# A two-layer perceiver block: front of the kernel reordered, first residual by batch, key tiles moved, query rotation moved to GpSimd

### What is the reference?

```python
# step 1: attention flow over the context (q = ctx, c = layernorm(x))
s = (c @ w_c + b_c)[:, :, None] + (q @ w_q + b_q)[:, None, :] + cq      # cq uses w_cq
c2q = softmax(s, axis=2) @ q
q2c = softmax(max(s, axis=2), axis=1) @ c
x = x + concat([c, c2q, c * c2q, c * q2c]) @ W_l.T + b_l
# step 2: sparse attention, 128 keys, the 32 best by index score are kept
h = layernorm(x); Q, K, V = split(h @ w_qkv.T + b_qkv); Q, K = rope(Q), rope(K)
index = sum_heads(relu(iq @ ik.T) * iw)
x = x + softmax(Q @ K.T / sqrt(128) + (0 where index in top 32 else -inf)) @ V @ w_o.T + b_o
# step 3: FFN with gelu.  step 4: 16-head attention over the 2048 context rows:
#         K = ctx @ Wk.T + bk, V = ctx @ Wv.T + bv
# step 5: 16-head self-attention.  step 6: routed FFN
```

### What does the change do?

- Step 1: `weigh` holds the context block in TensorE and streams the turned probabilities, so its result is already [feature, query]; the transposes of c2q go, and the division by the softmax sum moves into the residual addition. Each batch's part is projected and added by itself, and the norm of batch 0 is begun before batch 1 is ready. The first turned block goes to ScalarE before `probs0(1)`, and one `scores0` tile goes behind the first `turn_p`.
- Key tiles: three (`keys(0)` to `keys(2)`) stay ahead of step 1's residual, where there were five; the VectorE split of tiles 2 to 5 goes behind the norm, and tiles 6 and 7 are split by ScalarE and GpSimd alone.
- Step 2: index queries, index keys and index scores are computed ahead of Q and K; Q is rotated by GpSimd (ScalarE adds the bias), as K was; V and `with_bias(1)` are computed behind the top-32 selection.
- Values: `values(0)` is computed after the logits, 1 and 2 around the norm of step 3, 3 to 7 around that of step 4; the number of `awake` matmuls falls.

```diff
 # TensorE
+mm(bank(2 + b)[:, 0:128], ctxN[:, b, 4 * j + c, :],
+   PT0[:, b, 512 * j + 128 * c:512 * j + 128 * c + 128], ...)
-mm(bank(2 + b)[:, 0:128], PT0[...], ctxN[:, b, 4 * j + c, :], ...)
...
+for j in range(3): scores0(1, j)
+turn_p(0); scores0(1, 3); turn_p(1); weigh(0); turn_p(2)
 pe.wait_ge(sem("rowmax"), 1)
+weigh(1); turn_p(3); weigh(2); turn_p(4); weigh(3)
+turn_p(5); weigh(4)
 (q2c)
+turn_p(6); keys(0); weigh(5); project_c2q(0); turn_p(7); keys(1)
+for b in range(B): project_x(b)
+weigh(6); weigh(7); keys(2); project_c2q(1)
+keys(3); keys(4); ln_turn_of(1, 0, ...); ln_turn_of(1, 1, ...); keys(5)
 (iq, ik)
+(iw); query_key(0, 0); (index scores); query_key(0, 1); query_key(1, 0); query_key(1, 1)
+keys(6); keys(7); (V); (logits); values(0)
-awake(10, to=2, cols=256)
...
+values(1); (mask flag); values(2); awake(2, cols=256)
-awake(9, cols=256)
 ln_turn(2)
...
-values(7); awake(8)
+for i in range(3, 6): values(i)
 ln_turn(3)
 (queries of step 4)
-awake(10, to=6)
+for i in range(6, 8): values(i)
+awake(2, to=6)
 # VectorE
+link(v.scalar_tensor_tensor(X[1][:, 0, :], bank(5)[:, 256:384], rden0[:, 0:1], XB[0][:, 0, :], ALU.mult, ALU.add))
+product(1)
+ln_stats_of(1, 0)
+v.scalar_tensor_tensor(X[1][:, 1, :], bank(2)[:, 256:384], rden0[:, 1:2], XB[0][:, 1, :], ALU.mult, ALU.add)
+ln_stats_of(1, 1); ln_apply_of(1, 0); ln_apply_of(1, 1)
+for i in range(2, K_RES): key_rest(i)      # K_RES = 6
-rotate(qr, ...); (V); key_rest(7)
 # ScalarE
+key_hi(5); (relu); for i in (0, 1): (bias of q or k); key_hi(6 + i); key_full(6 + i)
+(Pm); key_mid(6); (PmT); key_mid(7); (aT)
 # GpSimd
+for i, (dst, ta, tb) in enumerate(((qr, t1, t2), (kr, t3, t4))): (two multiplications and an addition)
+pool.tensor_tensor(kfull[...], kfull[...], kparts[:, b, 0, ...], ALU.subtract)   # tiles 6, 7
```

More of the change, by code:

```diff
@@ L28 @@
 STEPS = 4 * UNITS
-V_BANK = (1, 0, 0, 1, 0, 1, 0, 1)
+V_BANK = (2, 0, 2, 0, 1, 0, 1, 0)
+K_BANK = (6, 7, 6, 7, 0, 1, 0, 1)
+K_RES = 6
+ON_ACT = (0, 3, 5, 7)
+LN_AT = (0, 1, 3, 4, 5, 7)
 S_FILL = 14
@@ L163, in build @@
         after_keys = P0[:, 0, 0:1024]
-        c2q = after_keys[:, 0:256].rearrange("p (b d) -> p b d", b=B)
+        kfull = P0[:, 1, 0:1024].rearrange("p (i k) -> p i k", i=2)
         c2qT, x3T, x4T = (after_keys[:, 256 * i:256 * (i + 1)] for i in range(1, 4))
@@ L263, in ring_ps, with ln_count, turned_count @@
             return bank(RING_BANK[RING_SLOT[kind, i] % 3])
-        def ln_count(i, b):
-            return 4 + B * (i - 4) + b + 1
+        def ln_count(i, b=0):
+            return LN_AT[i] + b + 1
+        def turned_count(n, act):
+            return len([m for m in range(n + 1) if (m in ON_ACT) == act])
         def s4_half(j):
@@ L386, in key_lo @@
                                    ALU.subtract).then_inc(sem("k_lo"), 1)
[L388 to L391, removed]
+            key_lo(0)
+            key_lo(1)
+            ln_power_of(1, 0)
+            ln_power_of(1, 1)
+            for i in range(2, K_RES):
                 key_lo(i)
             pool.wait_ge(sem("ld_cst"), 16)
[L395 to L401, removed]
+            for i, (dst, ta, tb) in enumerate(((qr, t1, t2), (kr, t3, t4))):
+                for j, (t, tab) in enumerate(((ta, "cos"), (tb, "sin"))):
+                    pool.wait_ge(sem("qk_b"), 2 * i + j + 1)
+                    pool.tensor_tensor(t.rearrange("p (b s) -> p b s", b=B), t.rearrange("p (b s) -> p b s", b=B),
+                                       w("cst", tab).unsqueeze(1).to_broadcast([128, B, S]), ALU.mult).then_inc(
+                        sem("qk_turn"), 1)
+                pool.wait_ge(sem("qk_turn"), 2 * i + 2)
+                pool.tensor_tensor(dst, ta, tb, ALU.add).then_inc(sem("qk_rotated"), 1)
+            for i in range(K_RES, 8):
+                b, k = i // 4, (i % 4) * 512
+                pool.wait_ge(sem("k_full"), i - K_RES + 1)
+                pool.tensor_tensor(kfull[:, i - K_RES, :], kfull[:, i - K_RES, :], kparts[:, b, 0, k:k + 512],
+                                   ALU.subtract).then_inc(sem("k_rest"), 1)
+            for i in range(K_RES, 8):
+                b, k = i // 4, (i % 4) * 512
+                pool.wait_ge(sem("k_mid_act"), i - K_RES + 1)
+                pool.tensor_tensor(kparts[:, b, 2, k:k + 512], kfull[:, i - K_RES, :], kparts[:, b, 1, k:k + 512],
+                                   ALU.subtract).then_inc(sem("k_lo"), 1)
             ln_power(2)
+            ln_power(3)
             for b in range(B):
@@ L493, in probs0, with turned0, c2q_turned @@
                                accum_out=den0[:, b:b + 1]).then_inc(sem("probs"), 1)
[L495 to L497 removed]
+            def turned0(n):
+                b, j = n // 4, n % 4
+                act.wait_ge(sem("pT_ps"), n + 1)
+                act.activation(PT0[:, b, 512 * j:512 * (j + 1)], bank(n % 2), ACT.Copy).then_inc(sem("pT_act"), 1)
+            def c2q_turned(b):
+                act.wait_ge(sem("c2q_ps"), b + 1)
+                act.activation(c2qT[:, 128 * b:128 * b + 128], bank(2 + b)[:, 0:128], ACT.Copy).then_inc(sem("c2q"), 1)
             probs0(0)
+            turned0(0)
             probs0(1)
[L501 to L503 removed]
             act.wait_ge(sem("rm_max"), 1)
@@ L518, in _ @@
                                scale=q2c[:, b:b + 1]).then_inc(sem("x4T"), 1)
[L519 to L522, removed]
+            act.wait_ge(sem("ld_wB"), 16)
+            key_hi(0)
+            turned0(7)
+            key_hi(1)
+            c2q_turned(1)
+            for i in range(2, 5):
                 key_hi(i)
@@ L557, in _ @@
                                accum_out=den1[:, b:b + 1]).then_inc(sem("probs"), 1)
+            key_mid(K_RES)
+            act.wait_ge(sem("turn_ps"), 1)
+            act.activation(PmT, bank(0)[:, 0:256], ACT.Copy).then_inc(sem("turned"), 1)
+            key_mid(K_RES + 1)
             act.wait_ge(sem("turn_ps"), 2)
-            act.activation(PmT, bank(0)[:, 0:256], ACT.Copy).then_inc(sem("turned"), 1)
-            act.wait_ge(sem("turn_ps"), 3)
             act.activation(aT, bank(1)[:, 0:256], ACT.Copy).then_inc(sem("turned"), 1)
             act.preload_act_table(ACT.Gelu_apprx_tanh)
+            for i in range(3):
+                value_out(i)
             ln_turned(2, bank(4)[:, 0:256])
@@ L576, in _ @@
             act.preload_act_table(ACT.Exp)
-            value_out(7)
+            for i in range(3, 6):
+                value_out(i)
             ln_turned(3, bank(4)[:, 0:256])
@@ L583, in _ @@
                 sem("q3_hi"), 1)
+            for i in range(6, 8):
+                value_out(i)
             def query_stack(g):
@@ L770, in row_max, with turned, product @@
                 v.tensor_reduce(mx0[:, b:b + 1], pm0[:, b, :], AX.X, ALU.max, negate=True).then_inc(sem("mx0"), 1)
-            def turned(b, j):
-                v.wait_ge(sem("pT_ps"), 4 * b + j + 1)
-                v.tensor_copy(PT0[:, b, 512 * j:512 * (j + 1)], bank(0)).then_inc(sem("pT_dve"), 1)
+            def turned(n):
+                b, j = n // 4, n % 4
+                v.wait_ge(sem("pT_ps"), n + 1)
+                v.tensor_copy(PT0[:, b, 512 * j:512 * (j + 1)], bank(n % 2)).then_inc(sem("pT_dve"), 1)
+            def product(b):
+                q = slice(128 * b, 128 * b + 128)
+                v.wait_ge(sem("c2q"), b + 1)
+                v.tensor_tensor(x3T[:, q], hT[0][:, q], c2qT[:, q], ALU.mult).then_inc(sem("x3T"), 1)
             for j in range(4):
@@ L790, in _ @@
             v.tensor_tensor(rowmax[:, :], cwc[:, :], mx0[:, :], ALU.subtract).then_inc(sem("rowmax"), 1)
-            turned(0, 0)
-            with_bias(0, "b_l")
[L793 to L798, removed]
+            turned(1)
+            turned(2)
@@ L799, in _ @@
+            v.wait_ge(sem("rm_ps"), 1)
+            link(v.tensor_copy(rmT[:, :], bank(3)[0:B, 256:384]))
+            v.tensor_reduce(rsm[:, 0:1], rmT[:, :], AX.X, ALU.max, negate=True).then_inc(sem("rm_max"), 1)
+            with_bias(0, "b_l")
             v.wait_ge(sem("erow"), 1)
             v.reciprocal(rsm[:, 2:3], rsm[:, 1:2]).then_inc(sem("erow_sum"), 1)
-            key_rest(1)
-            key_rest(2)
-            turned(1, 0)
+            turned(4)
+            v.wait_ge(sem("probs"), 2)
@@ L804, in _ @@
+            link(v.reciprocal(rden0[:, :], den0[:, :]))
             v.wait_ge(sem("batt_ps"), 1)
             v.tensor_copy(batt[:, :], bank(4)[:, 128:128 + B]).then_inc(sem("batt"), 1)
[L806 to L813, removed]
@@ L815, in _ @@
-            c2q_out(0)
+            product(0)
             v.wait_ge(sem("q2c_ps"), 1)
             v.tensor_copy(q2c[:, :], bank(5)[:, 0:B]).then_inc(sem("q2c"), 1)
[L818 to L821, removed]
+            turned(6)
+            v.wait_ge(sem("ld_wB"), 16)
+            key_rest(0)
+            key_rest(1)
             v.wait_ge(sem("xb"), 1)
+            v.wait_ge(sem("part0_ps"), 2)
@@ L829, in _ @@
             v.wait_ge(sem("x_ready"), 1)
[L830 to L836, removed]
```

(217 more changed lines are left out.)

114 lines of the change are left out of this document (56 added, 58 removed).

### Where does the old version spend its time?

The page is one execution under the profiler, slowest core; times in us unless marked ns, Lnnn a source line. Parts: engine busy times, 40 slices in busy tenths (PEclk is TensorE's granted clock), DMA queues, the critical chain, the costliest instruction groups (busy, mean ns, idle before and its releaser), DMA issues.

```text
span 209.9 us, 4811 instructions
## 1 busy us (share of the span) xinstructions
PE 190.1 (91%) x1884; PEld 119.9 (57%) x1888; DVE 148.6 (71%) x356; ACT 124.7 (59%) x206; POOL 40.4 (19%) x113
## 2 busy tenths in 40 slices
PE   4998999898889999899999999999999999978983
PEld 4656697688557443455555555555556456435553
DVE  2376745779755469989999999999998134675561
ACT  2036443555515232788888998888889943235440
POOL 5000531606030201111111111111112014910200
PEclk9999999999999999999999999999999999999999
DMA  5999999202688840007061615100000000000001
GB/s 121 387 329 322 410 410 402 86 0 60 241 172 150 155 136 11 3 0 151 6 137 16 130 23 119 37 3 0 3 3 2 3 0 0 0 3 0 3 0 28
DMA packets 6607, 21.32 MB, mean 102 GB/s; under 512 B 1196, under 2 KB 2220, under 8 KB 5548
## 3 DMA queue, kind: packets, MB, share of 16 engines
q1 hardware_dynamic: 6008, 19.98, 33.7%
q10 hardware_dynamic: 576, 1.02, 1.4%
HBM read 17.72 MB, written 3.28 MB: 100 GB/s over the span
## 4 chain that ended last, share of the span: by engine, by line
PE 69%; DVE 14%; issue 9%; POOL 3%; ACT 2%; DMA 1%; DVEq 0%; POOLq 0%; ACTq 0%
PE psum L1139 64%; DVE pmx L974 8%; PE psum L1187 1%; POOL kparts L385 1%; DMA x<-in_x 1%; DVE kparts L758 1%; PE psum L1145 1%; POOL rstd L365 1%; POOL PT L397 1%; DVE h L727 1%; DVE kres L751 1%; DVE ctxT L1033 1%; PE psum L1651 1%; PE psum L1520 0%; ACT PT L639 0%
## 5 line engine op out<-in xcount | busy, mean ns | idle before, releaser
L974 DVE TENSOR_REDUCE pmx<-psum 128x1 f32<-128x512 f32 x128 | 80.7, 683 | 7.6 <-PE psum L1139 7.4
L619 ACT ACTIVATE PT<-psum 128x1024 f32<-128x1024 f32 x64 | 64.0, 1025 | 6.5 <-PE psum L1139 4.1
L1139 PE MATMUL psum<-kst,qs 51*128 51x512 bf16 x128 | 40.7, 383 | 5.0 <-DVE pmx L974 4.8
L1139 PE MATMUL psum<-qs,kst 51*128 51x128 bf16 x512 | 38.5, 218 | 0.1
L1139 PE MATMUL psum<-PT,vext 128*32 128x256 f32 x512 | 38.0, 388 | 0.0
L1139 PEld LDWEIGHTS psum<-qs,kst 51*128 51x128 bf16 x512 | 26.3, 94 | 2.0 <-ACT PT L619 1.0
L1139 PEld LDWEIGHTS psum<-kst,qs 51*128 51x128 bf16 x128 | 11.8, 93 | 23.6 <-DVE pmx L974 12.2
L417 POOL CAST mt<-nmx 128x2 bf16<-128x2 f32 x16 | 3.1, 193 | 77.3 <-DVE nmx L968 77.3
L1139 PE MATMUL psum<-sel,identb 128*128 128x512 bf16 (+1 forms) x74 | 16.4, 332 | 0.3 <-issue 0.2
L1139 PEld LDWEIGHTS psum<-PT,vext 128*32 128x32 f32 x512 | 11.5, 108 | 6.8 <-ACT PT L619 0.5
L385 POOL TENSOR_TENSOR kparts<-kres,kparts 128x512 bf16<-128x512 f32 x8 | 9.4, 1175 | 28.4 <-DVE kparts L758 28.4
(11 more groups left out here) (234 smaller groups left out, 284.9 us busy)
## 6 DMA issues: line engine op xcount, KB each, us to landing
k_stack_dram<-kparts SPq DMA_DIRECT2D x6, 512.0 KB, 6.3
kst<-k_stack_dram SPq DMA_DIRECT2D x16, 192.0 KB
ctxT<-in_ctxT SPq DMA_DIRECT2D x4, 512.0 KB, 6.5
kst<-in_mask SPq DMA_DIRECT2D x2, 1024.0 KB, 12.5
kst<-k_stack_dram SPq DMA_DIRECT2D x16, 128.0 KB
kst<-k_stack_dram SPq DMA_DIRECT2D x16, 64.0 KB
wG<-in_wG SPq DMA_DIRECT2D x1, 772.0 KB, 16.0
sel<-in_sel SPq DMA_DIRECT2D x1, 768.0 KB, 9.6
```

The lines of the kernel that those rows point to most:

```text
L619: act.activation(pt_ring[:, n % 4, :], bank(2 + 2 * (n % 2), 2), ACT.Exp, scale=DH ** -0.5).then_inc(sem("p3"), 1)
L974: v.tensor_reduce(pmx[:, u % 4, e, c:c + 1], ring_ps("tile", m), AX.X, ALU.max).then_inc(sem("s_red"), 1)
L1139: return pe.matmul(o, lhsT, rhs, start=start, stop=stop, **kw)
```

### How fast was the old version?

| what | value |
|---|---|
| median of 3 runs | 211.41 us (211.05 to 211.62) |
| the profiled execution: its own time / its span | 211.7 us / 209.9 us |
| busy: PE, DVE, ACT, POOL | 190.1, 148.6, 124.7, 40.4 us |
| granted TensorE clock, all slices | 9 tenths or more |
| 20 to 30 us: PE, DVE, ACT busy | 10.00, 6.43, 5.16 us |
| 40 to 50 us: PE, DVE, ACT busy | 10.00, 7.60, 5.69 us |
| 50 to 60 us: PE, DVE, ACT busy | 8.60, 7.59, 4.24 us |

### What was expected?

One dependent chain, through TensorE then VectorE, was taken to bound the front: 4.1 + 2.2 + 1.5 - 0.2 - 0.6 = 7.0 us less, 204.4 us; unplaced new waits made 204.9 us likeliest, range 202.8 to 208.2.

### Did it help?

About level: a run takes 0.43% more time than it did.

The changed kernel takes 212.43 us (median of 20 runs, 211.51 to 213.93), the kernel before 211.42 us (20 runs, 210.99 to 212.03): 1.0 us slower, ratio 1.0043, 95% interval 1.0029 to 1.0057. The profiled execution took 212.04 us, with a span of 210.3 us. Now and then an execution of any of these kernels falls into a slower state (one of the kernel before took 263.2 us); the ratios leave these out, the medians and ranges do not.

The account below looks back on a forecast made before the run.

Parts of the forecast that it names:

- The residual 3.5 us earlier and h 4.1 us earlier: Step 1: fewer key tiles ahead and no c2q transposes bring the residual 3.5 us earlier; the batched norm brings h 4.1.
- About 5 us remain from h to the first sum: Step 2: index projections go first, four VectorE key splits of about 1.1 us stay ahead; 7.2 us becomes 5, gaining 2.2.
- The selection ends 7.8 us earlier: Step 2, top 32: gains of 4.1 and 2.2 us, plus 1.5 from the eighth key split and its wait leaving.
- a slightly longer wait for the logits: Step 2, behind the selection: GpSimd rotates queries and keys, so the logits' wait grows from 0.58 to about 0.8 us.
- The granted clock falls to its half level: Strongest slower case: TensorE idles around the selection, 14 us of matmuls up to step 4 double, about 218 us; slower overall 0.07.
- The moved key pieces and values cost perhaps 0.6 us more: Steps 2 to 4: key pieces and value work moved there cost perhaps 0.6 us more.
- A late key store: Slower case at step 4, called less likely: step 4 begins 7 us earlier and the stacks have that slack; no own chance.

### Why was the prediction wrong?

The prediction said 204.9 us (202.8 to 208.2), faster with a chance of 0.9; the kernel takes 212.43, 1.0 us more than before. The main cause: GpSimd's work, above all the newly added rotation of the queries, lies beside VectorE's eight index sums, and each sum waits for the GpSimd instruction beside it, so that they take 6.9 us in place of 2.15. With GpSimd's rotation held until the sums were done, they took 3.0 us; with the queries rotated by VectorE as before, 2.06 us, and together with fillers that kept the clock up that kernel took 208.62 us (ratio to before 0.986), against 211.33 us (0.998) with fillers alone. Four unused multiplications on GpSimd beside the sums of the kernel before stretched them from 2.15 to 4.2 us; that kernel was 1% slower, in part because the rotation of the keys stood behind these multiplications and came 1.8 us later.

- **"The residual 3.5 us earlier and h 4.1 us earlier."** Right in kind, too large: 2.3 and 3.0 us. In the new order TensorE waits 1.47 us for the context from DRAM, which landed at about 17.1 us; before, its first use came at 17.8 us and no wait was seen.
- **"About 5 us remain from h to the first sum."** It was 5.8. The four key splits of VectorE took 5.7 us, not 4.4: three of the four casts took 0.82 us in place of 0.43, beside GpSimd's subtractions. The kernel before showed a cast of 0.83 us in the same place, beside a GpSimd subtraction, next to casts of 0.43; that row was the warning, and it was not followed up.
- **"The selection ends 7.8 us earlier."** This is the step that failed: it took the sums at their length of before (2.15 us) and put the overlap with GpSimd's rotation at nothing; the rotation was priced only by a slightly longer wait for the logits (0.8 us in place of 0.58). At 6.9 us the sums took back 4.8 us; the selection ended near 50.9 us, about 1.2 us earlier than before. The logits were ready at 46.7 us, ahead of the selection, and were not waited for.
- **"The granted clock falls to its half level", named as the way to the other side, at 218 us.** It did fall, but the kernel came out slower by 1.0 us mainly by the other path. TensorE stood still for 2.75 us and worked for 1 us before the clock fell at 47 us; it worked 1 us more, stood still for 4.26 us, and had worked again for nearly 5 us when the clock rose at 57 us. In between the rows show 0.50 (1.2 GHz). The price was about 1.4 us by fillers that kept the clock at 1.00, not 14 us: the half level lasted 10 us and not until step 4, and little of TensorE's work on the chain lies in those 10 us.
- **"The moved key pieces and values cost perhaps 0.6 us more."** In the profiled execution the third norm ended 0.8 us earlier than before (60.27 against 61.07 us) and was turned no earlier (61.08 against 61.06), as two groups of value matmuls and the mask flag stand ahead of it in TensorE's queue; with the clock kept up it was turned 0.2 us after its end. The fourth norm took 0.94 us in place of 0.60 beside a GpSimd memset that had been moved there from the third norm, which gained as much by it. VectorE's mask took 3.32 us in place of 2.36 beside the two GpSimd subtractions of the moved key tiles; once the clock was kept up, this was what the second residual waited for.
- **A late key store, named as less likely, did not come.** The last key piece was ready at 57.6 us, and TensorE shows no wait for loaded keys at the start of step 4 (75.2 us).

Of the 7.5 us between 204.9 and 212.43, the rotation moved back to VectorE and the fillers together brought 3.8. The rest lies in the terms that were too large by the trace (1.1 us at h, 0.8 us at the first sum) and in what no run took apart.

On the shared cause the Trainium skill, SBUF — State Buffer, "Who interferes with whom", says that a VectorE instruction with two SBUF inputs contends with a GpSimd instruction that reads SBUF, and that the shared pair of ports is an exclusive lock, held by whoever issued first. By that rule the six later sums (two SBUF inputs) wait and the subtractions that read PSUM do not: the trace agrees, 0.35 us against 0.81 to 1.24 for a sum, and 0.74 to 0.75 us with and without GpSimd beside it for the split that reads PSUM. The traces show the same hold-up for instructions with one SBUF tensor: 1.21 and 0.76 us in place of 0.28 for the first two sums, 0.82 in place of 0.43 for a cast. On the clock, TensorE: Matmul & The Clock Gate of the Trainium skill, "What's actually happening", says that the throttled state is the default and activity releases it; the rows (0.50 behind the idle stretch of 2.75 us, 1.00 again after nearly 5 us of work) agree.

Two points stay open. The profiled executions differ by 0.3 us (211.7 and 212.04), the medians by 1.0, and the changed kernel spreads more (2.4 us against 1.0). The clock does not explain this: ten executions with a mean clock of 0.975 or 0.976 took 211.88 to 213.01 us, ten with 0.983 or 0.984 took 211.51 to 213.93. It does explain most of the spread of the kernel with the rotation held back: two executions with 0.992 took 209.02 and 209.09 us, eight with 0.976 took 211.18 to 212.57, and with fillers that kept the clock up the spread fell from 3.55 to 1.6 us. And the wait for the context, 1.05 to 1.47 us in the five traces of the changed kernel and its variants, was not taken away by an experiment.

### What carries over to other kernels?

Before work is moved to an idle GpSimd, look at what VectorE will do in those microseconds. In these traces casts and `tensor_scalar` from SBUF and instructions with two SBUF operands were held up until the end of the GpSimd instruction beside them. So many small VectorE instructions cost about as much as the GpSimd instructions beside them are long: here eight sums took 0.87 us each, where alone they take 0.27. Put GpSimd's work beside VectorE instructions that read PSUM, or beside ones that a trace has shown to keep their times, as here the maxima of the selection. And when filler work is moved away from TensorE's waits, the clock's price comes on top.

### What did the runs show of the hardware?

- Small VectorE instructions beside longer GpSimd ones go in step with them, one by one: sums of 0.35 us took 0.81 to 1.24 us beside GpSimd instructions of 0.72 to 1.20 us. MAX8 (0.48 us for two) and MATCH_REPLACE8 (0.27 us) kept their times beside GpSimd.
- Both sides can lose: two GpSimd subtractions took 3.98 us, where two of the same shape took 2.3 elsewhere, beside the mask of VectorE, which took 3.32 in place of 2.36.
- The same stretch of 4.6 us of idle TensorE cost executions of one and the same kernel a different part of the clock: in two of ten the clock over the span was 0.992 (209.0 and 209.1 us), in eight 0.976 (211.2 us and more).
